# Row statistics on ScalarE, key-value sums kept in PSUM, and an attention schedule moved by a slot, in an adaptive-norm transformer block

**Trace summary.** One profiled execution on the slowest core, in us unless ns is written; L12 is line 12 of the kernel. 1 busy time (PEld: TensorE's weight loads), 2 busy tenths in 40 slices (PEclk: granted clock), 3 DMA queues, 4 the chain that ended last, 5 costly groups with the idle time before them and its releaser, 6 DMA issues.

```text
span 1244.0 us, 14205 instructions
## 1 busy us (share of the span) xinstructions
PE 1163.0 (93%) x5462; PEld 543.5 (44%) x5462; DVE 751.4 (60%) x1105; ACT 392.9 (32%) x609; POOL 353.8 (28%) x337
## 2 busy tenths in 40 slices
PE   4689998899997987999999999999999999999998
PEld 1244444445544333444444444444444444444443
DVE  6897999998565478787786997957411110001000
ACT  3245556456546313242242432324142200000000
POOL 3101000000303426254372563726242211111211
PEclk8799999999999998999999999999999999999999
DMA  9902211221121441121221223112121324444441
GB/s 324 283 2 68 81 48 55 102 68 32 71 68 41 163 169 66 69 92 48 102 76 49 94 74 111 68 74 77 53 98 50 142 106 159 159 159 159 169 151 65
DMA packets 52229, 125.79 MB, mean 101 GB/s; under 512 B 5216, under 2 KB 15456, under 8 KB 47040
## 3 DMA queue, kind: packets, MB, share of 16 engines
q1 hardware_dynamic: 52160, 124.87, 28.9%
HBM read 77.15 MB, written 47.71 MB: 100 GB/s over the span
## 4 chain that ended last, share of the span: by engine, by line
PE 76%; DVE 12%; issue 6%; ACT 4%; POOL 1%; DMA 1%; SPq 0%; POOLq 0%; DVEq 0%; ACTq 0%
PE bank L1128 23%; PE bank L1129 23%; PE bank L1130 23%; DVE look_buf L893 3%; PE bank L1190 2%; PE bank L1136 1%; PE bank L1266 1%; DVE w_ffn L893 1%; PE bank L1308 1%; DMA w_ffn<-in_wmod 1%; ACT h L583 1%; DVE look_buf L890 1%; ACT h_f L584 1%; DVE shared L912 1%; PE bank L1249 1%
## 5 line engine op out<-in xcount | busy, mean ns | idle before, releaser
L1128 PE MATMUL bank<-h,w_ffn 128*128 128x512 f16 (+1 forms) x528 | 203.4, 385 | 13.9 <-POOL h L516 11.4
L1129 PE MATMUL bank<-h,w_ffn 128*128 128x512 f16 (+1 forms) x528 | 203.0, 385 | 0.0
L1130 PE MATMUL bank<-h,w_ffn 128*128 128x512 f16 (+1 forms) x528 | 202.8, 384 | 0.0
L539 POOL TENSOR_TENSOR shared<-hid_f,shared 128x512 f16<-128x512 f32 (+1 forms) x88 | 111.3, 1265 | 318.0 <-ACT shared L714 318.0
L1062 DVE SCALAR_TENSOR_TENSOR hid_f<-bank,sc,shared 128x512 f32<-128x512 f32 (+1 forms) x88 | 65.8, 748 | 150.2 <-PE bank L1130 114.9
L1069 DVE SCALAR_TENSOR_TENSOR shared<-bank,sc,gb_row 128x512 f32<-128x512 f32 x32 | 24.0, 751 | 215.6 <-PE bank L1130 215.6
L1128 PE MATMUL bank<-w_ffn 128*128 128x512 f16 (+1 forms) x352 | 136.3, 387 | 0.9 <-DVE hid_f L1062 0.9
L714 ACT ACTIVATE shared<-hid_f 128x512 f16<-128x512 f32 (+1 forms) x88 | 55.4, 630 | 257.4 <-DVE hid_f L1062 257.4
L1129 PE MATMUL bank<-w_ffn 128*128 128x512 f16 (+1 forms) x352 | 136.2, 387 | 0.0
L1130 PE MATMUL bank<-w_ffn 128*128 128x512 f16 (+1 forms) x352 | 136.2, 387 | 0.0
L1128 PE MATMUL bank<-arena,h 128*128 128x512 f16 x256 | 98.9, 386 | 6.6 <-issue 3.1
(11 more groups left out here) (189 smaller groups left out, 1994.3 us busy)
## 6 DMA issues: line engine op xcount, KB each, us to landing
hid_dram<-shared SPq DMA_DIRECT2D x80, 256.0 KB, 2.0
w_ffn<-hid_dram SPq DMA_DIRECT2D x8, 2560.0 KB, 9.6
xg<-in_x SPq DMA_DIRECT2D x16, 1024.0 KB, 6.9
qp_dram<-qp SPq DMA_DIRECT2D x8, 1024.0 KB, 4.9
x_dram<-xg SPq DMA_DIRECT2D x8, 1024.0 KB, 4.0
xg<-x_dram SPq DMA_DIRECT2D x8, 1024.0 KB, 5.0
out<-xg SPq DMA_DIRECT2D x7, 1024.0 KB, 11.1
qp<-qp_dram SPq DMA_DIRECT2D x6, 1024.0 KB, 5.2
```

The costliest lines, as they stand in the source:

```text
L539: pool.tensor_tensor(hid[0:m, e % HIDS, 1], hid_f[0:m, e % 2], hid[0:m, e % HIDS, 0], ALU.subtract).then_inc(hid_done, 1)
L1128: pe.matmul(dst, a_hi, b_hi, start=first, stop=False)
L1129: pe.matmul(dst, a_hi, b_lo, start=False, stop=False)
L1130: last = pe.matmul(dst, a_lo, b_hi, start=False, stop=end)
```

**Starting point.**

| | us |
|---|---|
| median of 3 runs | 1248.17 (1248.15 to 1250.17) |
| profiled execution, its own time | 1245.79 |
| its span | 1244.0 |
| TensorE busy | 1163.0 (93%) |
| VectorE busy | 751.4 (60%) |
| ScalarE busy | 392.9 (32%) |
| GpSimd busy | 353.8 (28%) |
| TensorE idle ahead of matmuls, first 560 us, all releasers | 73 |

**Task.**

```python
h = _layernorm(x) * (1 + ca) + sa
q, k, v = h @ q_w.T + q_b, h @ k_w.T + k_b, h @ v_w.T + v_b        # 16 heads of 32
qp, kp = elu(q) + 1, elu(k) + 1
kv = einsum('bhsd,bhse->bhde', kp, v)                               # a sum over the 2048 rows of a batch
z = einsum('bhsd,bhd->bhs', qp, kp.sum(axis=2))
attn = einsum('bhsd,bhde->bhse', qp, kv) / (z + 1e-6)
x = x + ga * (attn @ o_w.T + o_b)
h = _layernorm(x) * (1 + cb) + sb
x = x + gb * ((silu(h @ lut[gate_idx].T) * (h @ lut[up_idx].T)) @ lut[down_idx].T)   # 1376 inner
```

**Modification.**

- First-phase statistics: VectorE's `bn_stats`/`bn_aggr` go. ScalarE makes the sum of each row with a running sum (slot 0), GpSimd turns it into minus the mean, ScalarE squares x less the mean with a running sum (slot 2), and GpSimd makes the reciprocal deviation. The passes write their full output into the `h` buffer that is free. Normalizing moves from slot 3 to 4, the transposes from 5 to 6 (slot 7 stays in groups 0 and 6).
- The kp x v products of a batch's four groups stay in PSUM; VectorE copies them out once a batch.
- Start: the first k bias step is put ahead of the query weight's split, and the maximum of the query weight behind output 0 instead of 1.
- Group 0's attention in group 7's slots stands one slot earlier, its transposes in slots 9 and 10 instead of 11, and its `h2` steps on ScalarE among the q steps instead of behind them.
- Second phase: group 0's two held chunks move from group 1's stage to the next one, beside those of group 1; the h steps around the boundaries are reordered, and the split of the second batch's output weights moves one stage on.

```diff
 STAGES = [[(0, j) for j in range(HELD)],
-          [(1, j) for j in range(HELD)] + [(0, j) for j in range(HELD, FC)],
-          [(1, j) for j in range(HELD, FC)] + [(2, j) for j in range(FC)]]
+          [(1, j) for j in range(HELD)],
+          [(g, j) for j in range(HELD, FC) for g in range(2)] + [(2, j) for j in range(FC)]]
...
-        XN_SLOT, XT_SLOT, M_LATE = 3, 5, 2
+        SUM_SLOT, SQUARE_SLOT, XN_SLOT, XT_SLOT, M_LATE = 0, 2, 4, 6, 1
...
+            def norm_a(n):
+                wait_apart(pool, xn_done, 4 * n)
+                wait_apart(pool, stats_raw, 4 * n + 4)
+                pool.tensor_scalar(x_nmean, x_sum, -1.0 / HID, 0.0, ALU.mult, ALU.add).then_inc(nmr_done, 1)
+                wait_apart(pool, stats_done, 4 * n + 4)
+                pool.tensor_scalar(ve, x_square, 1.0 / HID, LN_EPS, ALU.mult, ALU.add).then_inc(ve_done, 1)
...
+            def x_sums(n, par):
+                act.wait_ge(x_in[par], 16 * (n // 2 + 1))
+                for t in range(TILES):
+                    act.activation(x_junk[par][:, t], xg[:, par, t], ACT.Identity, accum_out=x_sum[:, t:t + 1]).then_inc(stats_raw, 1)
+
+            def x_squares(n, par):
+                act.wait_ge(nmr_done, 2 * n + 3)
+                for t in range(TILES):
+                    act.activation(x_junk[par][:, t], xg[:, par, t], ACT.Square, bias=x_nmean[:, t:t + 1], accum_out=x_square[:, t:t + 1]).then_inc(stats_done, 1)
...
-            stage_a(7, 1, False, {6: [lambda: qs_all(1)]})
-            for c in range(KC):
-                h_b(0, c)
+            stage_a(7, 1, False, {6: [lambda: qs_all(1)], 9: [lambda: h_b(0, 0), lambda: h_b(0, 1)], 10: [lambda: h_b(0, 2)], 11: [lambda: h_b(0, 3)]})
...
-            def stats_a(n, par):
-                dve.wait_ge(x_in[par], 16 * (n // 2 + 1))
-                dve.wait_ge(nmr_done, 2 * n + 2)
-                for t in range(TILES):
-                    dve.bn_stats(stats[:, t], xg[:, par, t]).then_inc(stats_raw, 1)
-                for t in range(TILES):
-                    wait_apart(dve, stats_raw, 4 * n + t + 1)
-                    dve.bn_aggr(mv[:, t], stats[:, t]).then_inc(stats_done, 1)
...
             absmax(raw[2], S_Q)
+            dve.wait_ge(rows_in, 2 * 16)
+            k_bias(0, 0)
             weight(2, S_Q, N_Q, C_INV_Q)
...
-            def kv_sum(g):
-                dve.wait_ge(kv_done, 4 * g + 8)
+            def kv_out(b):
+                dve.wait_ge(kv_done, 4 * PER_BATCH * (b + 1) + 4)
                 for i in range(2):
-                    acc = kv[:, g // PER_BATCH, 2 * i:2 * i + 2]
-                    dve.wait_ge(kv_read, 2 * g + i + 1)
-                    dve.tensor_tensor(acc, acc, kv_bank[i], ALU.add).then_inc(kv_read, 1)
+                    dve.tensor_copy(kv[:, b, 2 * i:2 * i + 2], kv_bank[i]).then_inc(kv_read, 1)
...
                     last = pe.matmul(bank[6 + c // 2][:, at:at + n], kp[:, t % 2, c * P:(c + 1) * P], v_one[:, t % 2, c],
-                                     start=(t == 0 and c % 2 == 0), stop=(t == TILES - 1), skip_group_check=True)
+                                     start=(g % PER_BATCH == 0 and t == 0 and c % 2 == 0),
+                                     stop=(g % PER_BATCH == PER_BATCH - 1 and t == TILES - 1), skip_group_check=True)
...
-                    if first and o == 1:
+                    if first and o == 0:
                         all_max(N_Q, S_Q, bank[6][:, 0:P])
...
-            stage_a(7, 1, False, {3: [lambda: o_piece(0, 0)], 4: [lambda: o_piece(0, 1)], 5: [lambda: o_piece(0, 2)], 6: [lambda: o_piece(0, 3)],
-                                  11: [lambda c=c: t_piece(0, c) for c in range(KC)]})
+            stage_a(7, 1, False, {2: [lambda: o_piece(0, 0)], 3: [lambda: o_piece(0, 1)], 4: [lambda: o_piece(0, 2)], 5: [lambda: o_piece(0, 3)],
+                                  9: [lambda: t_piece(0, 0), lambda: t_piece(0, 1)], 10: [lambda: t_piece(0, 2), lambda: t_piece(0, 3)]})
```

More of the change, by code:

```diff
@@ L201, in adaln_kernel @@
         mv = sb("mv", [P, TILES, 2], F32)
+        x_sum, x_square, x_nmean = (stats[:, i, 0:TILES] for i in range(3))
+        x_junk = [h[:, i].rearrange("p a k n -> p (a k n)").bitcast(F32).rearrange("p (t n) -> p t n", t=TILES) for i in range(2)]
         bank = [ctx.enter_context(nc.psum_tensor(f"bank{i}", [P, HID], F32)) for i in range(8)]
@@ L461, in norm @@
                 wait_apart(pool, s_nmr, 2 * n + 4)
+            def norm_a(n):
[4 more added lines that the diff above has]
+                pool.tensor_scalar(ve, x_square, 1.0 / HID, LN_EPS, ALU.mult, ALU.add).then_inc(ve_done, 1)
+                pool.wait_ge(ve_done, n + 1)
+                pool.tensor_tensor(rstd, ve, half, ALU.pow).then_inc(rstd_done, 1)
+                wait_apart(pool, rstd_done, n + 1)
+                pool.wait_ge(nmr_done, 2 * n + 3)
+                pool.tensor_tensor(nmr, x_nmean, rstd, ALU.mult).then_inc(nmr_done, 1)
+                wait_apart(pool, nmr_done, 2 * n + 4)
             link(pool.memset(ident[:], 0.0))
@@ L469, in _ @@
             link(pool.memset(half, -0.5))
-            link(pool.memset(kv[:].rearrange("p b k n -> p (b k n)"), 0.0))
             pool.memset(v_one[:, :, :, P:P + 1], 1.0).then_inc(consts, 1)
             pool.wait_ge(consts, 1)
-            norm(0, stats_done, ve_done, rstd_done, nmr_done)
+            norm_a(0)
             link(pool.memset(head_out[:], 0.0))
@@ L478, in _ @@
                                         pattern=[[-COPIES, P // HEAD], [0, HEAD]], channel_multiplier=1))
-            def norm_a(n):
-                wait_apart(pool, xn_done, 4 * n)
-                norm(n, stats_done, ve_done, rstd_done, nmr_done)
             def h_lo_a(n, par, c):
@@ L543, in stage_b @@
                 if s == 0:
-                    before = {0: [lambda: xob(1, 1)], 2: [lambda: qn_lo(1, 0), lambda: qn_lo(1, 1)], 3: [lambda: qn_lo(1, 2), lambda: qn_lo(1, 3)], 8: [lambda: h_lo_b(1, 1)]}
+                    before = {0: [lambda: xob(1, 1)], 2: [lambda: qn_lo(1, 0), lambda: qn_lo(1, 1)], 3: [lambda: qn_lo(1, 2), lambda: qn_lo(1, 3)], 7: [lambda: h_lo_b(1, 0)], 8: [lambda: h_lo_b(1, 2), lambda: h_lo_b(1, 3)]}
                     after = {5: [lambda: xn_b(1, 1, xn2)],
-                             7: [lambda: qn_lo(2, 0), lambda: qn_lo(2, 1), lambda: h_lo_b(1, 0)],
-                             8: [lambda: h_lo_b(1, 2), lambda: h_lo_b(1, 3), lambda: qn_lo(2, 2), lambda: qn_lo(2, 3)]}
+                             7: [lambda: h_lo_b(1, 1), lambda: qn_lo(2, 0), lambda: qn_lo(2, 1)],
+                             8: [lambda: qn_lo(2, 2), lambda: qn_lo(2, 3)]}
                 else:
@@ L553, in stage_b @@
                         before[7] = [lambda: qn_lo(n + 1, 2), lambda: qn_lo(n + 1, 3)]
-                        before[9] = [lambda: xob(n + 1, 1 - par)]
+                        (after if s == 1 else before)[8 if s == 1 else 9] = [lambda: xob(n + 1, 1 - par)]
                     if s == 1:
@@ L630, in stage_a @@
                         k_acts(g, o // 2)
+                    if more and o == SUM_SLOT:
+                        x_sums(g + 1, 1 - par)
+                    if more and o == SQUARE_SLOT:
+                        x_squares(g + 1, 1 - par)
                     if more and o == XN_SLOT:
@@ L678, in row_out @@
                 act.activation((ga_row, gb_row)[i // 2][:, i % 2], bank[(i + 1) % 2][:], ACT.Copy).then_inc(rows_read, 1)
-            act.wait_ge(nmr_done, 4)
+            x_sums(0, 0)
+            x_squares(0, 0)
             for t in range(TILES):
-                act.activation(xg[:, 0, t], xg[:, 0, t], ACT.Identity, bias=nmr[:, t:t + 1],
-                               scale=rstd[:, t:t + 1]).then_inc(xn_done, 1)
+                xn_a(0, 0, t)
             act.wait_ge(h1_ready, 1)
@@ L719, in stage_b @@
                     before = {0: [lambda: den(1)], 2: [lambda: qn_hi(1, 0), lambda: qn_hi(1, 1)], 3: [lambda: qn_hi(1, 2), lambda: qn_hi(1, 3)],
-                              6: [lambda: den(2)], 7: [lambda: h_b(1, 0), lambda: qn_hi(2, 0), lambda: qn_hi(2, 1)], 8: [lambda: h_b(1, 2)]}
-                    after = {3: [lambda: qs_all(2)], 7: [lambda: h_b(1, 1)], 8: [lambda: h_b(1, 3), lambda: qn_hi(2, 2), lambda: qn_hi(2, 3)]}
+                              6: [lambda: den(2)], 7: [lambda: h_b(1, 0), lambda: qn_hi(2, 0), lambda: qn_hi(2, 1)], 8: [lambda: h_b(1, 2), lambda: h_b(1, 3)]}
+                    after = {3: [lambda: qs_all(2)], 7: [lambda: h_b(1, 1)], 8: [lambda: qn_hi(2, 2), lambda: qn_hi(2, 3)]}
                 else:
@@ L743, in _ @@
         def _(dve):
-            primed(dve, ((kv_read, 2), (y_read, 4)))
+            primed(dve, ((y_read, 4),))
             step = [0]
@@ L803, in mod_scale, with k_bias @@
                     link(dve.tensor_scalar(modm[:, 2 * i + w], src[:, w, :, :, 0], c1(C_SPLIT), None, ALU.mult))
-            def stats_a(n, par):
-                dve.wait_ge(x_in[par], 16 * (n // 2 + 1))
-                dve.wait_ge(nmr_done, 2 * n + 2)
```

(54 more changed lines are left out.)

**Effect.** Run time went down by 1.5%.

The changed kernel took 1227.59 us, the median of 4 runs (1222.22 to 1231.5), against 1248.16 us before (1245.83 to 1250.17): a ratio of 0.9845 with a 95% interval of 0.9828 to 0.9863, or 17 to 21 us less. The profiled execution is the quickest of the four (1222.22 us, span 1220.4 us), so the two traces differ by 23.6 us of span; the medians differ by 20.6 us. The four runs lie 9 us apart, where those of before lie 4 us apart.

What follows compares the result with a forecast made beforehand. The prediction took VectorE to bound the stages of groups 2 to 4, and TensorE group 1's stage and most of the second phase. Gains of 10 + 7 + 6 + 2 + 2 = 27 us gave 1221 us, range 1211 to 1235 us.

Steps and rivals of the forecast that it cites:

- Stages of groups 2 to 4: First phase, three stages: VectorE's floor falls to 36.9 us, under TensorE's 37.2; 3.3 us less in each, 10 us.
- Groups 5 and 6 together: First phase, stages 5 and 6: the change brings 2 us less.
- Start-up: Ahead of the first key-value product: statistics and bias step leave the queue, the split starts earlier; 7 us less, first stage included.
- Group 1's stage: First phase, group 1: already bound by TensorE, so no gain.
- End of the first phase: Wait for the low half of h: earlier transposes and h steps leave some 5 us of wait; 6 us less.
- The next boundary: Second phase, its next boundary: 2 us less; elsewhere there TensorE bounds and keeps its work.
- The slower rival: Eight stages: ScalarE's in-order passes delay v copy and k exponential, TensorE waits for kp; 1262 us, chance of slower 0.04.
- the middle: Whole kernel: the forecast time of 1221 us, from a summed gain of 27 us.

**Why the time came out near the forecast, and which steps were wrong.**

The main cause of the 20.6 us is that TensorE stopped waiting for VectorE in the first phase. Of the 23.6 us between the two profiled executions 16.7 us are TensorE's idle time. Two kinds of wait on VectorE's queue shrank by 15.9 us: those for kp (17.6 to 9.6 us) and the one ahead of the first key-value product (9.0 to 1.1 us). The wait for the low half of h shrank by 4.5 us, and the others, taken together, grew by some 4 us. The row statistics of the next group (2.9 us) stood in that queue just ahead of a stage's first k steps. With them alone put back on VectorE the kernel took 1236.3 us, 8 us more (ratio to the kernel before 0.9910 against 0.9845), and the waits for kp in the first 280 us were 17.3 us in 11 waits, against 7.4 us in 3 with the change and 16.8 us in 11 before it.

Three other parts stand beside it. With the second phase's old order the kernel took 1233.6 us, 7 us more, and an 8.4 us wait for the low half of h was back. With the first bias step at its old place behind the query weight's split it took 1232.3 us; its interval does not separate that from 1227.6, but the gap in the trace does, 6.2 us for 1.1. With the key-value sums added in every group again, on a kernel that took 1221.1 us, it took 1227.2, and most of that is a lower clock whose reason is open. The parts were undone one at a time, and their prices do not have to add up.

- **Stages of groups 2 to 4, forecast 10 us less.** The three took 5.2 us less in the traces (123.1 to 118.0 us). The forecast had VectorE's work as their floor and took 3.6 us off it, to 36.9 us, just under TensorE's 37.2. The mechanism was right: the waits for kp in these stages fell from 11.5 to 4.4 us. The term was mis-sized. VectorE's work fell by 2.5, 3.2 and 2.5 us only, and at 37.3 to 37.9 us it stays above TensorE's 36.7; kp waits of 2.0 and 2.4 us stayed in two of the stages, the second with a lower clock behind it, and 1.8 us for a late normalization came into the third.
- **Groups 5 and 6 together 2 us less. This step failed for group 6.** They brought 0.9 us: group 5's stage 4.3 us less, as a kp wait of 2.4 us and the low clock after it went away (0.96 before, 1.00 after), though VectorE had been busy only 34.9 of its 41.1 us; group 6's stage 3.4 us more. The forecast checked that ScalarE's added passes fit, and by load they do (29 us busy of 38.7), each close to the 0.73 us taken: 0.61 us from one to the next for the sums, 0.70 for the squares. It did not ask who feeds them and what stands behind them. In group 6's stage GpSimd made the mean only after additions that waited for a transfer; ScalarE stood still for 10.5 us, and TensorE waited 2.3 us for kp. With the mean put ahead of the additions that wait went, the stage took 48.2 us for 51.1, and the kernel 1221.1 us for 1227.6. A wait of 1.8 us for a scaling step that stands behind the four sum passes stayed.
- **Start-up, forecast 7 us less.** 7.8 us. The idle time ahead of the first key-value product fell from 9.0 to 1.1 us; put back alone, the old bias step made it 6.2 us and the old statistics 3.3 us. Normalization of group 0 ended later (TensorE waited 1.7 us for it), and the first projection began 1.2 us later; the 7.8 us have that in them.
- **Group 1's stage, forecast nothing.** 42.4 us in both.
- **End of the first phase, forecast 6 us less. This step failed.** Group 7's stage and the wait behind it gained 0.5 us. The forecast read an 8.4 us wait for the low half of h, the longest of its kind in the first 560 us, as standing at the end of the first phase. In the trace it stands at 479.7 to 488.1 us, at the next boundary; at the end of the first phase that wait was 3.0 us. With the attention put back one slot the time was the same (1219.8 against 1221.1 us): the earlier slots only exchanged 7.3 us of waits for 8.2.
- **The next boundary, forecast 2 us less, and nothing elsewhere in the second phase.** It was at this boundary that the 8.4 us wait fell to 2.2 us; 6.4 us came from chunks 0 to 8. Another 2.7 us came from chunks 9 to 32, where a 2.5 us wait for a look-up is gone. The miss above and this one are one misplaced wait and nearly cancel in the sum.
- **The slower rival, 1262 us** (ScalarE's passes hold up the k exponential in its in-order queue, in all eight stages), was the right kind of mechanism, in one stage of eight.

The range of 1211 to 1235 us held the time, and that is in part luck: the wait read at the wrong boundary cost the sum 5.5 us there and gave back 4.4 us at the next. The 6.6 us by which the middle missed are close to the 6 us that the medians give for the mean put first; the trace has 2.9 us of these in group 6's stage.

Part of every price is TensorE's clock. Between the profiled executions the mean granted clock rose from 0.979 to 0.985 of full speed. As the clock has two levels, 1.2 and 2.4 GHz, a mean of 0.979 over 1244.0 us is 52 us at the lower one, and 0.985 over 1220.4 us is 37 us. At the lower level the 128x512 f16 products start 0.43 us apart, at the upper 0.22 us. So at most half of that difference of 15 us, about 8 us of the 23.6, is clock, less where TensorE stood idle anyway; the busy time of the same 5462 matmuls fell by 6.9 us. The Trainium skill counts it alike (TensorE: Matmul & The Clock Gate, "HAM oscillation — how this bites in real kernels"): the penalty is the throttled time less the share that the clock still passes, so half at the lower level.

**What to carry to other kernels.**

Work moved off a full engine pays where it stood in the queue, not by its length alone: ask which steps stood behind it. When work moves to an engine with room, also follow what feeds it and what it now stands ahead of; a helper engine whose queue holds a wait for a transfer stopped an engine here that was only two thirds full (34.7 us of 51.1). And give every wait its time on the span before it is put to an edit, since a total over a long window does not say at which boundary its longest piece stands.

**What the runs showed of the hardware.**

- The run-to-run spread goes with the clock. The changed kernel's four runs went from 1222.2 to 1231.5 us, the quickest at a mean clock of 0.985 and the slowest at 0.978. In two traces group 6's stage, with the same code and the same kind of stop in it, took 51.1 and 55.9 us, the second with the clock low in it (0.92 in a window around it). Taking the stop out did not settle the spread: with it gone, four runs lay within 2.5 us at 0.986, but with group 7's slots put back besides, one of four took 1224.3 us at 0.981 where the others took 1219.7 to 1219.9; and with the stop in place and the second phase's old order, four runs lay within 2.7 us. Only one run of each kernel has a trace. The Trainium skill calls the number of slow matmuls at the start of one and the same kernel "run-variable" (TensorE: Matmul & The Clock Gate, "What's actually happening"); the runs here vary in their mean clock over the whole kernel.
- A running sum on ScalarE costs a second instruction: each pass of 0.62 us (0.71 us for the squares) is followed by a read of the accumulator shown with 0.19 us. They overlap, and a pass starts every 0.61 us (0.70 us).
- VectorE has the cheaper statistics by far (2.47 + 0.41 us for four tiles) against 5.2 us for the eight passes on ScalarE, and the dearer ones are still the better choice here.
